# A mixture-of-experts tail on eight cores: weight places in another order, the schedule a slot sooner, gathers between two weight halves

### Which function is being tuned?

```python
x = L0_attn_x                                    # [16, 2048, 1024] f32
mod = (silu(c) @ wmod).reshape(16, 6, 1, 1024)   # sa, ca, ga, sb, cb, gb
h = layernorm(x) * (1 + ca) + sa
x = x + ga * causal_mean(h)                      # softmax of a masked zero matrix
h = layernorm(x) * (1 + cb) + sb
probs = softmax(h @ gate_w.T)                    # 8 experts
w, sel = top_k(probs, 2)
comb = sum(one_hot(sel, 8) * w[..., None])
for e in range(8):                               # only 2 of 8 weigh in per token
    out = out + (h @ expert_w[e].T + expert_b[e]) * comb[:, e:e + 1]
x = x + gb * out
```

### What was edited?

The tail's unit q used places 1, 0, 2 in turn and now uses 2, 1, 0 (place 2 is the one in `tail`). The comparison that decides whether a load can be skipped follows: unit 0 has nothing in its place before it, so its flag is the constant 0. `schedule()` runs after slot NT instead of NT + 1. In GpSimd's program the loads of units 0 and 1 are issued a slot sooner, and in the tail loop WA of unit q + 3 stands ahead of the gather of hidden rows and WB behind it, and both halves of unit q + 4 stand ahead of `put_unit(q)`.

```diff
@@ -183,7 +183,7 @@
     dl = sb("dl", [128, 8])
     rows = sb("rows", [128, NTB])
     rowsI = sb("rowsI", [128, NB], I32)
-    ev = sb("ev", [128, 3 + NL])
+    ev = sb("ev", [128, 2 + NL])
     tb = sb("tb", [128, NTB])
     tw = sb("tw", [128, NTL])
     eq = sb("eq", [128, NTL])
@@ -308,7 +308,7 @@
 
     def place_of(l):
 
-        return l % 2 if l < NU else (1, 0, 2)[(l - NU) % 3]
+        return l % 2 if l < NU else (2, 1, 0)[(l - NU) % 3]
 
     def loads(l):
 
@@ -593,6 +593,7 @@
             eng.memset(gb0[:], 0.0).then_inc(S["v_ini"], 1)
             eng.memset(onesB[:], 1.0).then_inc(S["v_ini"], 1)
             eng.memset(ev[:], -1.0).then_inc(S["v_ini"], 1)
+            eng.memset(eq[:, 0:1], 0.0).then_inc(S["v_ini"], 1)
             ve.wait_ge(S["d_const"], 16)
             eng.tensor_copy(sutB[:], cst[:, C_SUT:C_SUT + 128]).then_inc(S["v_ini"], 1)
             eng.tensor_copy(cEG[:, 0:8], cst[:, C_E8:C_E8 + 8]).then_inc(S["v_ini"], 1)
@@ -727,7 +728,7 @@
             sem = S["v_pl"]
             c = placed(g) - (n + 11)
             ve.wait_ge(S["p_rg"], g + 1)
-            ve.wait_ge(S["v_ini"], 6)
+            ve.wait_ge(S["v_ini"], 7)
             ve.wait_ge(S["d_vals"], 16)
             for t in range(n):
                 o = 8 * (lo + t)
@@ -837,7 +838,7 @@
             if u:
                 ve.wait_ge(S["v_pos"], 6 * (u - 1) + 2)
             else:
-                ve.wait_ge(S["v_ini"], 8)
+                ve.wait_ge(S["v_ini"], 9)
             if u:
                 ve.wait_ge(sem, n)
             eng.max(m8[:], pend[:]).then_inc(sem, 1)
@@ -874,7 +875,7 @@
             eng.tensor_copy(Sc[:, 0:1], nA[:, 0:1]).then_inc(sem, 1)
             tt(dl[:], rb[:, 1:9], rb[:, 0:8], ALU.subtract).then_inc(sem, 1)
             ts(rows[:], cst[:, C_RB:C_RB + NTB], rb[:, 0:1], None, ALU.add).then_inc(sem, 1)
-            evm = ev[:, 3 + NU:3 + NL]
+            evm = ev[:, 2 + NU:2 + NL]
             eng.memset(evm, 0.0).then_inc(sem, 1)
             ve.wait_ge(sem, 5)
             stt(dl[:], nA[:], -float(UR), dl[:], ALU.mult, ALU.add).then_inc(sem, 1)
@@ -898,7 +899,7 @@
                 n += 1
             ve.wait_ge(sem, n)
             eng.tensor_copy(rowsI[:, NF:NB], rows[:]).then_inc(sem, 1)
-            tt(eq[:], evm, ev[:, NU:NL], ALU.is_equal).then_inc(sem, 1)
+            tt(eq[:, 1:NTL], evm[:, 1:NTL], ev[:, NU:NL - 1], ALU.is_equal).then_inc(sem, 1)
             ts(tw[:], evm, 128.0, cst[:, C_P:C_P + 1], ALU.mult, ALU.add).then_inc(sem, 1)
             n += 3
             ve.wait_ge(sem, n)
@@ -1077,7 +1078,7 @@
                 inv1(s + 2)
                 center(s + 2)
             gates(b + 2)
-            if s == NT + 1:
+            if s == NT:
                 n = schedule()
                 assert n == SCHED
         finish(NF - 1)
@@ -1487,8 +1488,11 @@
             u = s - LAG
             b = 2 * u
             gather(b + 2)
-            if s > NT:
+            if s == NT + 1:
                 weights_b(u + 1)
+            elif s == NT + 2:
+                weights_a(u + 2)
+                weights_b(u + 2)
             if u >= 1:
                 put(b - 2)
                 put(b - 1)
@@ -1506,31 +1510,33 @@
                 weights_b(u + 1)
             slots(b + 4)
             slots(b + 5)
-            weights_a(u + 2)
+            if s <= NT + 1:
+                weights_a(u + 2)
+            if s == NT + 1:
+                weights_b(u + 2)
+            elif s == NT + 2:
+                weights_a(u + 3)
         put(NF - 2)
         for j in range(NF, NB):
             q = 2 * (j - NF)
-            if q:
-                if q + 2 < NTL:
-                    weights_b(load(NF + q + 2))
-            else:
-                weights_b(load(NF + 1))
-                weights_a(load(NF + 2))
+            if q == 0:
                 weights_b(load(NF + 2))
+            if q + 3 < NTL:
+                weights_a(load(NF + q + 3))
             if j + 2 < NB:
                 gather(j + 2)
+            if q + 3 < NTL:
+                weights_b(load(NF + q + 3))
             if j + 4 < NB:
                 slots(j + 4)
             if q:
                 put_unit(q - 1)
             else:
                 put(NF - 1)
-            if q + 3 < NTL:
-                weights_a(load(NF + q + 3))
-                weights_b(load(NF + q + 3))
-            put_unit(q)
             if q + 4 < NTL:
                 weights_a(load(NF + q + 4))
+                weights_b(load(NF + q + 4))
+            put_unit(q)
         if NTL % 2 == 0:
             put_unit(NTL - 1)
         po.wait_ge(S["d_S0"], 16 * ((ND + 1) // 2))
```

### What does the profiler show before the change?

One profiled execution on the slowest core, in us unless ns is written; L12 is line 12 of the kernel. 1 busy time (PEld: TensorE's weight loads), 2 busy tenths in 40 slices (PEclk: granted clock), 3 DMA queues, 4 the chain that ended last, 5 costly groups with the idle time before them and its releaser, 6 DMA issues.

```text
span 1437.7 us, 16244 instructions; the slowest of 8 cores (1414.9 to 1437.7 us)
## 1 busy us (share of the span) xinstructions
PE 1242.9 (86%) x4492; PEld 553.5 (38%) x4492; DVE 823.0 (57%) x1777; ACT 414.8 (29%) x654; POOL 667.5 (46%) x465
## 2 busy tenths in 40 slices
PE   4755268989998899999999999999988698999992
PEld 1214134444444444444444444444443232333330
DVE  4698756656666566645555566654343254556652
ACT  2234233323333233332233332333111122223320
POOL 0160454545555555545455544644424265645641
PEclk9976569999999999988889999999999899999997
DMA  9997176999999899998777999999959948566474
GB/s 284 324 307 249 45 249 205 186 258 232 249 225 251 221 233 253 241 235 231 200 199 218 241 210 245 227 241 253 257 131 278 348 76 298 79 185 183 51 210 126
DMA packets 58008, 313.88 MB, mean 218 GB/s; under 512 B 17392, under 2 KB 17776, under 8 KB 47408
## 3 DMA queue, kind: packets, MB, share of 16 engines
q0 software_dynamic: 41296, 234.42, 62.9%
q1 hardware_dynamic: 16480, 78.30, 18.9%
q10 hardware_dynamic: 144, 0.13, 0.1%
HBM read 362.21 MB, written 70.16 MB: 301 GB/s over the span
## 4 chain that ended last, share of the span: by engine, by line
DMA 35%; PE 34%; issue 9%; DVE 8%; POOL 7%; another core or an unknown queue 5%; ACT 1%; DVEq 0%; POOLq 0%; SPq 0%; ACTq 0%
PE ps L446 23%; DMA lt<-slots,rowsI 11%; DMA slots<-vals,posI 11%; DMA wsl<-WB,widx 5%; PE ps L479 3%; POOL out L1443 2%; PE accp L479 2%; DMA home<-x 2%; DMA out<-home,lt 2%; DMA tail<-WB,widx 2%; POOL slots L1352 2%; DMA out<-home,ltb 2%; PE ps L439 2%; DMA wsl<-wmod 2%
## 5 line engine op out<-in xcount | busy, mean ns | idle before, releaser
L446 PE MATMUL ps<-wsl,home 128*128 128x512 f32 x1600 | 739.7, 620 | 7.8 <-DVE home L930 4.1
L446 PEld LDWEIGHTS ps<-wsl,home 128*128 128x128 f32 x1600 | 312.0, 199 | 380.0 <-issue 380.0
L1392 POOL DMA_INDIRECT home<-h1s,lt x68 | 88.2, 1297 | 204.8 <-DMA lt<-slots,rowsI 168.5
L915 DVE SCALAR_TENSOR_TENSOR home<-gb,lt,home 128x1024 f32<-128x1024 f32 x68 | 89.3, 1313 | 158.4 <-ACT home L1193 145.7
L1373 POOL DMA_INDIRECT lt<-slots,rowsI x68 | 71.9, 1058 | 158.8 <-DMA slots<-vals,posI 107.0
L930 DVE TENSOR_TENSOR home<-ps,wsl 128x512 f32<-128x512 f32 x100 | 67.4, 688 | 93.9 <-PE ps L446 85.6
L1352 POOL DMA_INDIRECT slots<-vals,posI x64 | 74.2, 1160 | 86.8 <-DVE vals L767 42.3
L479 PE MATMUL ps<-wsl,home 128*64 128x512 f32 x384 | 93.3, 638 | 23.8 <-DMA wsl<-WB,widx 13.5
L375 PE MATMUL accp<-tail,cst 128*128 128x512 f32 x128 | 74.4, 711 | 37.9 <-issue 15.3
L1202 ACT COPY home<-ps 128x512 f32<-128x512 f32 x136 | 73.6, 587 | 89.3 <-PE ps L439 72.4
L1443 POOL DMA_INDIRECT out<-home,lt x50 | 83.0, 1661 | 26.2 <-DVE home L936 13.8
(11 more groups left out here) (169 smaller groups left out, 1366.6 us busy)
## 6 DMA issues: line engine op xcount, KB each, us to landing
wsl<-wmod SPq DMA_DIRECT2D x12, 2048.0 KB, 21.3
tail<-x SPq DMA_DIRECT2D x24, 512.0 KB
out<-tail SPq DMA_DIRECT2D x24, 512.0 KB
h1s<-tail SPq DMA_DIRECT2D x24, 512.0 KB
home<-x SPq DMA_DIRECT2D x8, 512.0 KB
h1s<-home SPq DMA_DIRECT2D x8, 512.0 KB
out<-wsl SPq DMA_DIRECT2D x6, 512.0 KB
lt<-slots,rowsI POOLq DMA_INDIRECT x68, 13.6
```

What stands on the lines that cost most here:

```text
L446: return mm(bank(j, og)[:, :], hT[:, s * D + k * 128: s * D + (k + 1) * 128], wsl[:, w * WS + k * D + og * 512: w * WS + k * D + og * 512 ...
L915: stt(Gt[:, s * D:(s + 1) * D], gb1[:], ltf[:, c:c + 1], t0[:], ALU.mult, ALU.add).then_inc(S["v_G"], 1)
L1392: eng.indirect_dma_start(out=hG[:, s * D:(s + 1) * D], out_offset=None, in_=h1s[0:tiles(j) * 128, :], in_offset=token(j), bounds_check=las ...
```

### How long did it take before?

| | us |
|---|---|
| median of 3 runs | 1433.03 |
| lowest, highest | 1428.29, 1456.5 |
| the profiled execution's own time | 1439.33 |
| its span (core 7, the slowest) | 1437.7 |
| spans of the other cores | 1414.9 to 1430.5 |

### What was predicted before the run?

The prediction took weight traffic over DMA to cost the last 340 us, TensorE's 35 units of 64 tokens, its lost time. It summed 1433 - 15 - 6 = 1412 us, between 1398 and 1427.

### Faster or slower?

Change in run time: -0.85%.

With the change the kernel took 1421.65 us (median of 21 runs), the kernel before beside it 1437.39 us (21 runs). The ratio is 0.9915, with a 95% interval of 0.9893 to 0.9936: 0.85% faster, that is 12 us of 1433. Forecast were 21 us (1412 against 1433).

What follows compares the result with a forecast made beforehand.

Steps and rivals of the forecast that it cites:

- One load leaves the full queue: 15 us.: Where blocks give way to units: 4.7 MB moves from the full queue behind 1092.53 into earlier slack, saving 15 us.
- The schedule runs one slot sooner and delays TensorE as before: nothing.: Before the tail: VectorE's chain of about 10 us moves one slot sooner, delaying TensorE as before; no change in time.
- Inside the tail the weights are asked for sooner: 6 us.: Units 4 to 32: weights requested ahead of gather and store cut waits where experts change, a quarter of 24 us, 6 us.
- Stores come a unit later, but their buffers have units to spare.: Output stores in the tail: they come a unit later, but buffers have units to spare; no cost in the sum.
- The rival that was named: In the tail: late stores and gathers hold up VectorE and turns beyond the savings, about 1440 us; no separate chance given.

Runs made afterwards that it cites:

- the second run of the whole change: The whole change, unaltered, run again on the same chip as a second run of the loop put back; ratio to the kernel before 0.9938 (0.9848 to 1.0028), median 1410.89 us.

### Why was the prediction half right?

The main cause of the measured 12 us is the stretch in which blocks of 128 tokens give way to units of 64. Unit 0's weights go to a place that is free early, unit 1's to the place unit 0 had, and the schedule that both need is there a slot sooner; 4.7 MB of weights thus leave a DMA queue that was full (310 GB/s from 1110 to 1130 us) for a stretch in which it had run at 107 GB/s. On core 7 the first four units took 40.4 us instead of 55.0. A kernel with only this part, GpSimd's requests in the tail's loop left in their old order (called the loop put back in what follows), was as fast as the whole change within what the times can tell (ratio to the kernel before 0.989, 0.982 to 0.9959; the whole change 0.9915).

- **"One load leaves the full queue: 15 us."** The size is right: 14.6 us on core 7, and 15.7 us as the mean of cores 4 to 7 over the first five units (62.6 to 46.9). But the forecast gave all of it to the place of the weights, and it takes the early schedule too, as the next step shows.
- **"The schedule runs one slot sooner and delays TensorE as before: nothing."** Right for the delay, wrong for the price. It does hold TensorE once, for 4.08 us before and 4.35 us after on core 7. But in the kernel before it also held GpSimd, which stood still for 27.1 us on core 7 and then asked for everything at once; that stand was the slack in the queue. Moving the schedule alone took 7.5 us off the first five units on the two cores that kept full clock, where the forecast had nothing. With the whole change but the schedule late, the first five units took 58.5 us in the mean of cores 4 to 7, a gain of 4 us instead of 16. Places and schedule are no separate terms.
- **"Inside the tail the weights are asked for sooner: 6 us."** The 6 us are there, but they don't reach the time. Behind unit 4, TensorE waited for weights for 11.2 us in the mean of cores 4 to 7, and for 17.6 us with the loop put back (17.0 in the kernel before). But from unit 0 to the last product the kernel took 296.3 us with the new loop and 295.8 with the old one, since the new order brought waits of its own (next step). On core 7 units 4 to 32 did take 6.6 us less than before; that this matches the forecast is luck, since with the loop put back they took no longer. Over cores 4 to 7 the stretch behind unit 4 went from 252.7 to 249.4 us, and to 248.5 with the loop put back. What these 3 to 4 us come from is not settled; they come with the places, the schedule and the early loads. At the very end asking sooner did not help, since DMA was full (311 GB/s): the last unit's first half landed 22.6 us after it was asked for, and in the kernel before 17.2 us.
- **"Stores come a unit later, but their buffers have units to spare."** This is the step that failed. The sum has nothing for the stores and nothing for the gather of hidden rows, both of which the new loop puts behind weights. The buffers do have room; the end has none. The stores of the tail form a chain, each waiting for the one before to land. A store that is requested behind expert weights took 12 to 19 us to land instead of 5. With the last weights ahead of unit 30's store, the chain on core 7 is one store further behind when the products end: three stores of 5.5 us are left instead of two, and the stretch behind the last product is 27.5 us instead of 21.9. With the loop put back it was 21.0. In the mean of cores 4 to 7 it grew from 18.6 to 24.1 us. It need not be the very last weights: on core 5 the store requested at 1322.90 held up the next until 1338.39, and from there the chain ran at 5.3 to 6.5 us a store to the end without catching up, though the second half of unit 33's load landed in 2.6 us. The gathers of hidden rows, which fetch the tokens that the next block works on, cost as much: TensorE waited for hidden rows for 7.2 us in the mean of cores 4 to 7 (3.8 on core 7), 5.1 of them behind unit 4, and never on any core in the kernel before or with the loop put back. The Trainium skill (DMA: Bandwidth & Descriptors, Rules for kernel authors) says of an accumulating DMA that other accesses of the same bytes must wait for its semaphore, as nothing holds the bytes between its read and its write; by that the chain can't simply be run in parallel. That the chain is waited for shows in the traces, what would happen without it in none.
- **The rival that was named, stores and gathers late behind weights,** was the right mechanism in a smaller size. It cost 5.6 us at the end on core 7 and 3.8 us in waits for hidden rows; it was given as the way to 1440 us, and the other gains outweighed it.

On core 7 the parts from unit 0 on are -14.6 - 6.6 + 1.2 + 5.6 = -14.4 us where -21 was forecast; in the mean of cores 4 to 7 they are -13.4 us, and all cores and runs give 12.2 (0.85% of 1433). The last two units on core 7 took 1.2 us more, with the last unit's weights late. Moving the last two stores ahead of the last weights shortened the end to 22.0 us on core 7 and by 4.8 us in the mean of eight cores, but TensorE then ended about as much later (4.1 us in that mean): at the end stores and weights want the same queue, and what one gains the other loses.

What stays open is the granted clock. In the trace of the kernel before no core was below full pace in the first units except where TensorE waited. In the traces taken for the experiments, in most cores of the kernels with the new places, pairs of units took 18.2 us instead of 14.9 over the first 11 units, without a wait. There the granted clock was 0.81 with TensorE busy throughout. The move of the schedule alone showed it too, on six cores. Whether filling the gap brings the lower clock about, or those chips grant it to the kernel before as well, can't be said, as no trace of the kernel before was taken on them. Over whole executions no difference shows there: the mean granted clock was 0.908 over 12 runs of the whole change and 0.909 over 23 of the kernel before on the same chip.

### What carries over to other kernels?

Look at the queue's rate on both sides of a stretch that is starved by DMA: a full queue behind a slack one means that requests come too late, and a buffer that is free early for the first load, together with whatever computes its indices, is worth up to a whole load's time. Here neither part alone was: the early schedule alone gave 7.5 us on two cores, the rest of the change without it 4 us in the mean of four, where both together gave 16. When requests of one queue are put in another order, follow what was moved back to the very end of the kernel: a chain of stores, each waiting for the last to land, needs no more buffers to become the path; it is enough that it is one store further behind when the products end. Follow the small transfers that now stand behind the large ones as well: 6 us fewer waits for weights were paid with 5 us of waits for hidden rows. And price no earlier request where the transfer itself is the limit.

### What did the runs show of the hardware?

A store of 64 rows of 1024 values that adds into memory took 4.6 to 4.8 us from request to landing at the end of the changed kernel, with no weights ahead of it, so 5.3 to 5.6 us from one to the next. Behind expert weights the same store took 12 to 19 us in that trace; the one of unit 30 on core 7 took 12.8.

TensorE ran fully busy at a granted clock of 0.81, neither of its two levels, for over 100 us. Core 0 in the second run of the whole change:

```profile
1070.00:1120.00 50.00, 50.00 (x198) 16.88 (x199) 26.11 (x33) 11.44 (x18) 20.42 (x17) 0.81 0.74 210
1120.00:1170.00 50.00, 50.00 (x198) 16.36 (x194) 25.67 (x33) 12.05 (x18) 28.12 (x24) 0.81 0.80 241
```

Two units and a turn took 18.2 us there, 14.9 / 0.82. At that pace the weights are in time and TensorE waits for nothing, so a lower clock costs less in a starved stretch than its ratio says: units 0 to 4 took 44.9 us on this core, and 46.9 in the mean of cores 4 to 7 in the first trace of the changed kernel, where pairs of units that didn't wait mostly took 14.9. The Trainium skill (TensorE: Matmul & The Clock Gate, Seeing it yourself) tells of such a third state, 13/16 of full clock, and of the whole die being taken to it. The 0.81 here agrees in size, but not every core of the die had it: in the second run of the whole change cores 4 and 5 were at 0.81 from 1105 to 1160 us, and cores 6 and 7 at 0.95 to 1.00.
